# A four-layer residual graph kernel: mean-free first operand, variances from a two-column product, and a reordered first normalization

## The edit

- `e` is made mean-free: `W` is turned and multiplied by the centering matrix, the result replaces `W` in the product with `x`, and the centered `x` (which `xb` holds doubled) is added instead of `x`. So `h` needs no centering later.
- The variance of `h` is no longer the sum of squares of a centered product, eight activations of 64 columns per group with accumulation. One activation squares the 512 columns of `hT`, and four products with the two-column matrix `over_halves` sum them.
- The gamma matrix is the centering matrix with its rows scaled by one instruction; the two small products and two copies that made it before are gone.
- ScalarE issues the 4 transfers of `W` only and then runs one small activation; GpSimd issues the other 7, 4 of them ahead of the constants that it makes.
- Of the last panel's 8 degree sums ScalarE makes 4 instead of 2, VectorE 4 instead of 6.
- Between the passes, group b+1's first normalization is scaled ahead of group b's second, three buffers instead of two hold the groups, and the variances of groups 2 to 4 are made together after group 0 is turned.

```diff
-        turned_gamma = junk[:, 4:6, :].rearrange("p a f -> p (a f)")
+        Wt = junk[:, 0:4, :].rearrange("p (i a) f -> p i (a f)", i=2)
+        hvar = [turn[0][:, 0:KB], turn[1][:, 0:KB], tacc[:, 2 * K:2 * K + 3 * KB]]
...
+            pool.dma_start(dg[0:KU, :], diag_u.rearrange("(k p) -> k p", p=P)).then_inc(in_factors, 16)
+            pool.dma_start(dg[KU:K, :], diag_i.rearrange("(k p) -> k p", p=P)).then_inc(in_factors, 16)
+            for n, v in enumerate((par_u, par_i)):
+                pool.dma_start(par[:, 2 * n:2 * n + 2],
+                               v.rearrange("(a n) -> a n", a=1).broadcast_to([P, 2])).then_inc(in_factors, 16)
             pool.memset(center[:, :], -1.0 / F).then_inc(consts, 1)
...
+            pool.dma_start(rows[:, 1, :], beta.rearrange("(a n) -> a n", a=1).broadcast_to([P, F])).then_inc(in_beta, 16)
+            for h in range(2):
+                pool.dma_start(gamma_col[h * F:(h + 1) * F, :], gamma.rearrange("(n a) -> n a", a=1)).then_inc(in_beta, 16)
...
             for b in range(NB - 1):
-                w, u = hg[b % 2][:, :, :], sm[:, 5, b * KB:(b + 1) * KB]
-                pool.wait_ge(u_done, b + 2)
+                w, u = wb[b % 3], sm[:, 5, b * KB:(b + 1) * KB]
+                pool.wait_ge(u_done, b + 1)
                 pool.tensor_tensor(xb[:, b * KB:(b + 1) * KB, :], w,
                                    u.rearrange("p (n a) -> p n a", a=1).broadcast_to([P, KB, F]),
                                    ALU.mult).then_inc(x_ready[1], 1)
...
                     first_group(0, 0, grp, True)
-                pe.wait_ge(centerg_ready, 1)
-                turned(bank_of(0)[:, 0:P], centerg[:, :]).then_inc(turned_g, 1)
                 pe.wait_ge(xc_out, NB)
                 back_turned(0, 0)
-                pe.wait_ge(turned_g_out, 1)
-                mm(bank_of(1)[:, 0:P], center[:, :], turned_gamma, start=True, stop=True).then_inc(centered_g, 1)
                 later_panels(0)
+                pe.wait_ge(centerg_ready, 1)
+                pe.wait_ge(over_ready, 3)
...
+            def variance_of_h(b):
+
+                pe.wait_ge(sq_ready[0], b + 1)
+                for q in range(4):
+                    at_ = max(b - 2, 0) * KB + 2 * q
+                    last = mm(hvar[min(b, 2)][:, at_:at_ + 2], ez_flat[:, b * BANK + q * P:b * BANK + (q + 1) * P], over_halves[:, :],
+                              start=True, stop=True, skip_group_check=True)
+                last.then_inc(hvar_done, 1)
+
+            def product_with_gamma(b):
+
+                pe.wait_ge(hT_ready[0], 1 if b == 0 else 3)
+                if b:
+                    pe.wait_ge(hT_ready_v[0], 2)
+                for q in range(4):
+                    last = mm(norm_bank(b)[:, q * P:(q + 1) * P],
+                              hT[:, b * BANK + q * P:b * BANK + (q + 1) * P], centerg[:, :], start=True, stop=True)
+                last.then_inc(hg_back, 1)
+
+            def norm_group(b):
+
+                product_with_gamma(b)
+                variance_of_h(b)
...
-                    pe.wait_ge(*((sq_ready[0], i - 1) if s == 0 else (v_ready[2], i - 1)))
+                    pe.wait_ge(v_ready[2], i - 1)
                 for q in range(4):
-                    src = hT[:, c * BANK + q * P:c * BANK + (q + 1) * P]
-                    dst = turn[i % 2][:, q * P:(q + 1) * P]
-                    last = mm(dst, src, center[:, :], start=True, stop=True) if s == 0 else turned(dst, src)
+                    last = turned(turn[i % 2][:, q * P:(q + 1) * P], hT[:, c * BANK + q * P:c * BANK + (q + 1) * P])
-                if s == 0:
-                    if i:
-                        pe.wait_ge(hT_ready[0], 3)
-                        pe.wait_ge(hT_ready_v[0], 2)
-                    for q in range(4):
-
-                        last = mm(norm_bank(c)[:, q * P:(q + 1) * P],
-                                  hT[:, c * BANK + q * P:c * BANK + (q + 1) * P], centerg[:, :], start=True, stop=True)
-                    last.then_inc(hg_back, 1)
...
             turn_x(0, 0, 0, xa, bank_of(0))
             for b in range(NB):
-                if b + 1 < NB:
-                    turn_x(0, b + 1, b + 1, xa, bank_of(b + 1))
-                users = b * KB < KU
-                pe.wait_ge(in_Wu if users else in_Wi, 16 * 2)
-                project_x(0, b, bank_of(b), 0 if users else 1)
-                if b == 0:
-                    pe.wait_ge(consts, 10)
+                if b < 2:
+                    pe.wait_ge((in_Wu, in_Wi)[b], 16 * 2)
+                    pe.wait_ge(made_zero, 1)
+                    turned(bank_of(2 + b)[:, 0:P], W2[:, b, :]).then_inc(Wt_done, 1)
+                pe.wait_ge(consts, 10)
+                pe.wait_ge(xT_ready[0], b + 1)
                 if b >= 2:
                     pe.wait_ge(xc_out, b - 1)
                 for q in range(KB // 2):
                     last = mm(turn[b % 2][:, q * P:(q + 1) * P], xT[b % 2][:, q, :], center[:, :], start=True, stop=True)
                 last.then_inc(xc_done, 1)
+                if b < 2:
+                    pe.wait_ge(Wt_out, b + 1)
+                    mm(bank_of(NB - 1)[:, b * P:(b + 1) * P], Wt[:, b, :], center[:, :], start=True,
+                       stop=True).then_inc(Wc_done, 1)
                 if b == 0:
                     pe.wait_ge(in_factors, 16 * 4)
                     turned(tacc[:, 0:K], dg[0:K, :]).then_inc(dg_done, 1)
+                if b + 1 < NB:
+                    turn_x(0, b + 1, b + 1, xa, bank_of(b + 1))
+                users = b * KB < KU
+                pe.wait_ge(Wc_out, 1 if users else 2)
+                for q in range(KB // 2):
+                    last = mm(bank_of(b)[:, q * P:(q + 1) * P], xT[b % 2][:, q, :], W2[:, 0 if users else 1, :],
+                              start=True, stop=True)
+                last.then_inc(xw_done[0], 1)
             first_pass()
             add_degrees()
-            turn_group(0, 1)
+            variance_of_h(1)
+            product_with_gamma(1)
             for b in range(NB):
-                if b + 2 < NB:
-                    turn_group(0, b + 2)
-
                 turn_x(1, b, b, xb, norm_bank(b))
+                if b == 0:
+                    pe.wait_ge(deg_floor, 1)
+                    for later in range(2, NB):
+                        variance_of_h(later)
+                    product_with_gamma(2)
+                elif b + 2 < NB:
+                    product_with_gamma(b + 2)
                 ready = [2 * (b - 1), 2 * b - 1] if b else []
                 for grp in ready[:1]:
                     pe.wait_ge(v_ready[1], b)
...
             def squares_of_h(b):
 
-                act.wait_ge(h_back[0], b + 1)
-                src = turn[b % 2][:, :].rearrange("p (q h f) -> p h q f", q=4, h=2)
-                for k in range(KB):
-                    last = nc.scalar.activation(ez[:, b * KB + k, :], src[:, k // 4, k % 4, :], ACT.Square,
-                                                accum_out=sm[:, 1, b * KB + k:b * KB + k + 1])
-                last.then_inc(sq_ready[0], 1)
+                act.wait_ge(hT_ready[0], 1 if b == 0 else 3)
+                if b:
+                    act.wait_ge(hT_ready_v[0], 2)
+                nc.scalar.activation(ez_flat[:, b * BANK:(b + 1) * BANK], hT[:, b * BANK:(b + 1) * BANK],
+                                     ACT.Square).then_inc(sq_ready[0], 1)
 
             def squares_of_w(b):
 
                 act.wait_ge(cen_ready, b + 1)
-                nc.scalar.activation(junk, hg[b % 2], ACT.Square).then_inc(sq_ready[1], 1)
+                act.wait_ge(hvar_done, b + 1)
+                nc.scalar.activation(ez[:, b * KB:(b + 1) * KB, :], wb[b % 3], ACT.Square).then_inc(sq_ready[1], 1)
...
-                if i == 0:
-                    act.dma_start(dg[0:KU, :], diag_u.rearrange("(k p) -> k p", p=P)).then_inc(in_factors, 16)
-                    act.dma_start(dg[KU:K, :], diag_i.rearrange("(k p) -> k p", p=P)).then_inc(in_factors, 16)
-                    for n, v in enumerate((par_u, par_i)):
-                        act.dma_start(par[:, 2 * n:2 * n + 2],
-                                      v.rearrange("(a n) -> a n", a=1).broadcast_to([P, 2])).then_inc(in_factors, 16)
-            for i, v in ((1, beta), (0, gamma)):
-                act.dma_start(rows[:, i, :], v.rearrange("(a n) -> a n", a=1).broadcast_to([P, F])).then_inc(in_beta, 16)
+            nc.scalar.activation(sm[0:F, 1, 0:1], W2[0:F, 0, F:F + 1], copy)
             act.wait_ge(ident_ready, 2)
...
             for b in range(NB):
                 turned_out(0, b, bank_of(b))
-                if b == 2:
-                    act.wait_ge(in_beta, 16 * 2)
-                    nc.scalar.activation(junk[:, 0, :], rows[:, 1, :], copy, scale=-1.0 / F,
-                                         accum_out=sm[:, 5, 0:1]).then_inc(beta_mean, 1)
+                if b < 2:
+                    act.wait_ge(Wt_done, b + 1)
```

(162 more changed lines are left out.)

## The computation

```python
def _layernorm(x, axis=-1, eps=1e-05):
    m = jnp.mean(x, axis=axis, keepdims=True)
    v = jnp.var(x, axis=axis, keepdims=True)
    return (x - m) / jnp.sqrt(v + eps)

def L0(x, adj):            # the layer whose start and end the change touches
    u = par_u[0] * par_u[1] * (diag_u[:, None] * ego_u @ W_u) + ego_u
    i = par_i[0] * par_i[1] * (diag_i[:, None] * ego_i @ W_i) + ego_i
    e = jnp.concatenate([u, i], axis=0)
    h = adj @ (adj.T @ e)
    mu, var = mean(h), var(h)                      # over the 64 features
    return (h - mu) * rsqrt(var + LN_EPS) * ln_gamma + ln_beta + x

def L1(x, adj):
    deg = adj.sum(axis=0) + 1.0
    dinv = jnp.where(deg > 0, jax.lax.rsqrt(deg), 0.0)
    z = dinv[:, None] * (x @ W)
    return jax.nn.relu(dinv[:, None] * (adj.T @ z + z) + b)

x = _layernorm(x + L0(x, adj))
x = _layernorm(x + L1(x, adj))
x = _layernorm(x + L2(x, adj))     # 1 - 0.1 x - 0.01 sum(x * (adj @ x))
x = _layernorm(x + L3(x, adj))     # rank mask of adj's rows, weights 2**-k, times x @ weight
```

## Baseline

| what | before |
|---|---|
| median of 3 runs | 1110.22 us (1109.35 to 1112.74) |
| the profiled execution's own time | 1111.18 us |
| its span | 1109.5 us |
| busy over the span: PE, DVE, ACT, POOL | 1060.6 (96%), 884.8 (80%), 653.1 (59%), 60.4 (5%) us |
| mean granted TensorE clock | 0.988 of full |
| share of the chain that ended last: PE, ACT, DVE, issue | 90%, 4%, 3%, 2% |
| PE busy in 350-360 us, a stretch of the first pass | 10.00 of 10 us |
| PE busy in 400-410, 410-420, 420-430, 430-440 us | 6.68, 7.22, 8.42, 8.47 of 10 us each |
| ACT busy in the same four | 5.11, 5.38, 4.09, 1.19 of 10 us each |

### Its profile

How to read it: one execution, slowest core, us unless ns; L and a number is a source line. 1 busy time by engine, 2 the same in 40 slices (tenths; PEclk the granted TensorE clock), 3 DMA queues, 4 the chain that set the end, 5 groups by cost and what they waited for, 6 DMA issues and landing times.

```text
span 1109.5 us, 42005 instructions
## 1 busy us (share of the span) xinstructions
PE 1060.6 (96%) x16560; PEld 685.2 (62%) x16560; DVE 884.8 (80%) x1494; ACT 653.1 (59%) x1614; POOL 60.4 (5%) x138
## 2 busy tenths in 40 slices
PE   7889999999999978999999999999899999999996
PEld 6565666666666656666666666666555565655654
DVE  4989999999999975477887878787777667667675
ACT  2776778787878743323232332323267778778785
POOL 2000000000000001101010110101011000000000
PEclk9999999999999999999999999999999999999998
DMA  9999999999999606788989898998470495444301
GB/s 273 351 335 318 358 361 361 363 362 362 363 361 366 232 26 192 251 284 258 313 272 309 275 309 281 286 290 277 95 144 1 95 222 114 95 95 95 71 0 24
DMA packets 266954, 261.84 MB, mean 236 GB/s; under 512 B 26220, under 2 KB 266900, under 8 KB 266900
## 3 DMA queue, kind: packets, MB, share of 16 engines
q1 hardware_dynamic: 265936, 260.97, 77.4%
q10 hardware_dynamic: 964, 0.15, 0.1%
HBM read 232.25 MB, written 27.53 MB: 234 GB/s over the span
## 4 chain that ended last, share of the span: by engine, by line
PE 90%; ACT 4%; DVE 3%; issue 2%; ACTq 0%; POOL 0%; DVEq 0%; POOLq 0%
PE ps L498 31%; PE ps L540 25%; PE ps L720 8%; PE ps L751 7%; PE ps L753 7%; PE ps L553 7%; PE ps L491 1%; ACT at L983 1%; PE ps L524 1%; ACT work L839 1%; PE ps L477 1%; PE ps L727 1%; PE ps L664 1%; PE ps L689 0%; ACT ez L794 0%
## 5 line engine op out<-in xcount | busy, mean ns | idle before, releaser
L1079 DVE STREAM_TRANSPOSE at<-nat 128x1024 f32<-128x1024 f32 x380 | 436.8, 1209 | 44.8 <-PE ps L553 42.2
L498 PE MATMUL ps<-nat,ez 128*64 128x256 f32 x3200 | 357.9, 382 | 3.6 <-issue 2.9
L540 PE MATMUL ps<-at,xT 32*64 32x512 f32 x3840 | 336.4, 596 | 1.3 <-issue 1.3
L540 PE MATMUL ps<-at,tv 32*64 32x512 f32 x1280 | 325.0, 596 | 0.0
L498 PEld LDWEIGHTS ps<-nat,ez 128*64 128x64 f32 x3200 | 230.2, 137 | 117.8 <-issue 10.0
L983 ACT ACTIVATE at<-ps 128x512 int16<-128x512 f32 (+1 forms) x480 | 218.1, 528 | 64.5 <-PE ps L753 64.2
L1390 DVE CAST wr<-at 128x512 fp32r<-128x512 bf16 (+1 forms) x480 | 171.0, 387 | 82.3 <-ACT at L983 60.5
L839 ACT ACTIVATE work<-at 128x1280 bf16<-128x1280 f32 x154 | 193.3, 1256 | 0.5
L828 ACT ACTIVATE xT<-tv 32x128 f32<-32x128 f32 x480 | 147.5, 307 | 38.6 <-DVE tv L1242 31.4
L553 PEld LDWEIGHTS ps<-at,xT 32*64 32x64 f32 x3840 | 122.4, 131 | 58.8 <-issue 55.9
L540 PEld LDWEIGHTS ps<-at,xT 32*64 32x64 f32 x3840 | 117.6, 131 | 40.3 <-issue 40.0
(11 more groups left out here) (145 smaller groups left out, 651.8 us busy)
## 6 DMA issues: line engine op xcount, KB each, us to landing
nat<-in_adj SPq DMA_DIRECT2D x390, 512.0 KB, 7.1
mask_t<-hT SPq DMA_DIRECT2D x80, 320.0 KB, 6.9
nat<-mask_t SPq DMA_DIRECT2D x64, 320.0 KB, 6.9
at<-mask_t SPq DMA_DIRECT2D x16, 320.0 KB, 10.2
xa<-in_x SPq DMA_DIRECT2D x5, 256.0 KB, 4.8
ez<-xb SPq DMA_DIRECT2D x16, 80.0 KB, 2.2
out_x<-xa SPq DMA_DIRECT2D x16, 80.0 KB, 2.0
W<-in_L_gnn_W_u ACTq DMA_DIRECT2D x2, 16.0 KB, 3.8
```

The source lines that it names most:

```text
L498: return mm(tacc[h * F:(h + 1) * F, 0:PW], ez[:, k, :], nat[:, k, :], start=opens, stop=(k >= K - 2), skip_group_check=True)
L540: last = mm(hacc[h * F:(h + 1) * F, q * BANK:(q + 1) * BANK], x_of_quadrant(par_, q, x, j), cols[:, h, :, :], start=(first and c == 0), st ...
L1079: V.transpose(quad[par_][:, :, GK * grp:GK * (grp + 1), :].rearrange("p c k a -> p k c a"), nat[:, GK * grp:GK * (grp + 1), :].rearrange(" ...
```

## Timing with the edit

The kernel now needs 0.53% more time.

| what | before | after |
|---|---|---|
| median of 20 runs each | 1110.14 us (1106.52 to 1112.93) | 1115.19 us (1111.99 to 1119.91) |
| ratio to before, 95% interval | | 1.0053 (1.0042 to 1.0064) |
| the profiled execution's own time, its span | 1111.18, 1109.5 us | 1119.91, 1118.2 us |
| mean granted TensorE clock of the profiled execution | 0.988 | 0.982 |
| first copy of the first pass's first panel | 31.34 us | 31.50 us |

The change made the kernel slower: by 0.53% as the ratio has it, by 5.05 us or 0.45% as the two medians have it. The two profiled executions differ by 8.7 us of span, more than the medians' 5.05 us: the one of after is the slowest of its 20.

The account below looks back on a forecast made before the run. PE was taken as busy without a gap in the first pass, so the change could act only ahead of it and between the passes. Sum: 1110.2 - 1.2 - 0.3 - 2.7 = 1106.0 us, range 1102.0 to 1110.3 us.

Parts of the forecast that it names:

- The start gains 1.5 us: Ahead of the first pass: 1.2 us from ScalarE's earlier table and copy, 0.3 us from the gamma matrix's vanished detour.
- GpSimd's four transfers hold back the centering matrix: At the start, a sign of a miss: centering matrix held back beyond 9.25 us by GpSimd's issues, costing about 1 us.
- The squares of a group shrink from 1.75 to 0.68 us on ScalarE: Between the passes: one activation of 512 columns takes 0.68 us where one group's squares held ScalarE 1.75 us on the chain.
- Four variance products stay near 1 us: Between the passes on TensorE: same weight loads as the 1.06 us product; the centered product took 1.71 or 1.06 us.
- Group 0 is turned 4 us earlier: Between the passes: no longer behind group 1's squares, group 0's turning comes near 407.5 us instead of 411.52 us.
- Group 1's wait for the later groups' variances eats most of these 4 us: Between the passes: group 1 waits for the variances of all later groups, where most of the 4 us are lost.
- The 2.7 us of gain for the whole stage: Between the passes: 2.7 us counted off the stage's end, after group 1's wait for the later variances.
- The prediction's warning: Between the passes: joint wait on all variances delays group 1 past its old place, costing about 1 us; time 1112 us.

## Afterwards

### Why the prediction was wrong

It forecast 1106.0 us, a gain of 4.2 us; measured were 1115.19 us, a loss of 5.05 us. **The main cause: between the two passes over `adj` TensorE stands idle for 3.42 us and then works down its products at the lower clock level (1.2 GHz) for some 13 us, among them the three variances that now stand ahead of group 1 of the normalization.** Over the 28 us behind the first pass's last products, the degree products, the granted clock fell from 0.88 to 0.70, and the stage grew from 57.42 to 61.17 us. With that gap filled by 14 products that compute nothing of use, the changed kernel took 1109.8 us, 1.0009 times the kernel before instead of 1.0053, and the three variances in the queue took 3.07 us instead of 5.12.

- *The start gains 1.5 us.* No gain was measured: with the start of the change alone the kernel took 1109.48 us (1.0003, 0.9987 to 1.0018). That GpSimd's four transfers hold back the centering matrix was seen, and TensorE began on it at 7.16 us, where its first projection had begun at 9.25. But 1.8 of these 2.1 us were gone when the first pass opened (22.14 us against 22.44), with the turning and centering of the two W and the waits for their copies in between. And VectorE's work ahead of its copy of the first panel became longer: the copy came 8.9 us after the pass opened in both profiles with the old start and 9.4 us in all six with the new one. The copy's own time, 31.50 us against 31.34, tells nothing, as it ranges from 30.6 to 31.7 us over the profiles with the new start.
- *The squares of a group shrink from 1.75 to 0.68 us on ScalarE.* They did (0.62 us). It shortened nothing behind it, as the chain went on through TensorE.
- *Four variance products stay near 1 us.* This is the step that failed: the products were priced near the upper clock level, and where the clock would stand after the change was not asked. At the upper level they take 0.95 us (8 instructions), but in this stage they took 1.86 us, and those of three groups 4.91 us where 3 us were assumed. The prediction had a row at the lower clock before it, 1.71 us, but put nothing for it into its sum. In the old kernel the clock was low for some 3 us, back, and low again for some 3 us. After the change it stood low from about 406 to 419 us and again from about 423 to 426 us; stretches of 4 us from 408 to 420 us show 0.50, 0.50 and 0.58.
- *Group 0 is turned 4 us earlier.* Right in kind: 3.2 us earlier, counted from the end of the first pass.
- *Group 1's wait for the later groups' variances eats most of these 4 us.* It ate more: group 1 was turned 2.7 us later than before (19.4 against 16.7 us after the degree products). VectorE stood 4.21 us for the three variances, and the stage ended 3.75 us later instead of 2.7 us sooner. The 2.7 us of gain for the whole stage were set without a working from rows. The prediction's warning named this wait at about 1 us and 1112 us in all; its size was wrong, and it had no clock in it.

Which part is the order's and which the clock's? One profile of each kernel gives the granted clock over the 28 us behind the degree products, how long after them group 1 was turned, and the length of the stage between the copies of the two panels that enclose it; the ratio is from all runs:

| kernel | ratio | clock | group 1 | stage |
|---|---|---|---|---|
| before | 1 | 0.88 | 16.7 us | 57.42 us |
| before, with the start of the change | 1.0003 | 0.94 | 15.1 us | 55.57 us |
| before, with 10 filler products | 1.0025 | 0.88 | 16.6 us | 57.21 us |
| change | 1.0053 | 0.70 | 19.4 us | 61.17 us |
| change, variances one group at a time | 1.0039 | 0.70 | 15.9 us | 61.19 us |
| change, variance products 128 columns wide | 1.0033 | 0.76 | 17.1 us | 60.08 us |
| change, with 14 filler products | 1.0009 | 0.82 | 15.2 us | 57.25 us |
| change, wide products and filler | 1.0004 | 0.88 | 14.5 us | 57.27 us |

With the variances made one group at a time group 1 came 3.4 us sooner, group 3 no sooner, and the clock stayed low: so the place of group 1 in the queue is not the loss by itself. With wide products and filler the clock was that of before, and so was the stage: the new order is no gain either. There group 1 had 2.1 us of lead, and lost it by group 3, whose second normalization stands on VectorE behind the scaling of group 4, and that waits for a gamma product which TensorE makes only behind the turning of group 2.

The clock was low behind two things, and each was changed by itself. The gap is one: filled, it gave back 4.9 us. It is 3.42 us where the old kernel had 2.56, because the variance of group 1, which waits for ScalarE's squares (they start at 405.81 us, behind the root of group 0), stands ahead of its gamma product, which needs only `hT`, complete at 404.7 us. The clock fell behind the old kernel's gap too (2.04 us for the next 8 instructions); that the longer gap does more than the shorter one was not tested. The two-column products are the other: with 128 columns in place of 2, the gamma product behind them took 1.05 us instead of 2.05, without the filler and with it, in one profile of each. The kernel took 1114.23 us (1.0033) instead of 1115.19 (1.0053), two ratios whose intervals touch, so that the trace shows this second cause and the times hardly do. The Trainium skill, page "TensorE: Matmul & The Clock Gate", section "What's actually happening", says that "the default state is throttled, and activity releases the throttle"; the trace agrees as to the two levels, but not that activity always releases it: from 410 to 420 us TensorE was busy for 9.57 of 10 us by the profile, and its granted clock was 0.53.

What stays open: filler of 10 such products in its own gap made the old kernel slower by 2.8 us (1.0025), in runs that its profile doesn't show, so 4.9 us is what filling the gap brings in the changed kernel and not a price of the gap by itself. And 1.3 of the 5.05 us lie outside the stage, if its 3.75 us are typical; one profile of each kernel can't date them, as stretches with unchanged instructions differ by up to 3 us between executions. The stage itself does so: with the start of the change alone it has the old instructions, and it took 55.57 us at a granted clock of 0.94 against 57.42 us at 0.88.

### What to carry to other kernels

Ahead of moving work onto an engine with a varying clock, read the granted clock stretch by stretch where it will run, and price the work for both levels, not only for the one of the nearest row. A product that replaces one of the same weight load needn't be equal to it if it streams fewer columns: here the 8 instructions behind it took 2.05 us instead of 1.05. And where all later groups' small sums are made together ahead of group 1, group 1 pays for all of them. What needs no such sum, here the gamma product, could stand in front, in the gap; no run tried it.

### What the runs showed of the hardware

- Beside a load of 128 columns, 126 columns fewer to stream save little: 8 instructions with 128 x 128 float32 weights took 0.95 us with 2 columns and 1.06 us with 128, both at the upper level. The Trainium skill, page "TensorE: Matmul & The Clock Gate", section "LDWEIGHTS (loading the stationary operand)", prices a load by its columns alone; by its rule 128 columns are an estimate of 128 / 1.2 = 107 ns. The trace agrees roughly at the upper level, with 0.97 us for 8 loads, 121 ns each, and not at the lower one, with 1.83 us for 8 loads, 229 ns each (10.88 us in the kernel before).
- With the gap filled, the clock fell after the 24 two-column instructions with no idle time ahead (2.05 us for the next eight instructions); after the same 24 with 128 columns it didn't (1.05 us). It is one profile of each.
- The issue of each of the four small transfers took GpSimd 0.54 to 0.75 us, against 0.42 to 0.63 us on ScalarE's queue before.
- Filler products in the gap brought 4.9 us in one kernel (14 of them) and cost 2.8 us in the other (10 of them).
- The same instructions of the old stage ran at a granted clock of 0.88 in one profile and 0.94 in another, and took 57.42 and 55.57 us.
